# A second mixture of experts whose first 16 tiles are planned from 13 of 16 groups, with the last groups' routing among the tiles

**Profiler page.** How to read it: one execution, slowest core, us unless ns; L and a number is a source line. 1 busy time by engine, 2 the same in 40 slices (tenths; PEclk the granted TensorE clock), 3 DMA queues, 4 the chain that set the end, 5 groups by cost and what they waited for, 6 DMA issues and landing times. The chain is left out here.

```text
span 1814.9 us, 31895 instructions
## 1 busy us (share of the span) xinstructions
PE 1563.9 (86%) x9012; PEld 1294.3 (71%) x9012; DVE 1345.4 (74%) x3674; ACT 993.8 (55%) x2202; POOL 864.4 (48%) x823
## 2 busy tenths in 40 slices
PE   5899999999959992899999995988888639999970
PEld 3677777777747881788888884877777538888860
DVE  3566767676669983888888875799898528877764
ACT  2333232323237884777777774877677326666650
POOL 1135454545433004766666304488777525555550
PEclk9999999999889995999999996999899569999995
DMA  7865555555238872333333201121112146676638
GB/s 206 248 160 150 121 150 119 148 121 148 58 130 254 289 262 76 64 60 59 58 58 58 48 17 35 27 63 53 50 51 64 35 175 230 229 237 234 237 109 278
DMA packets 143064, 234.52 MB, mean 129 GB/s; under 512 B 21142, under 2 KB 77210, under 8 KB 137830
## 3 DMA queue, kind: packets, MB, share of 16 engines
q1 hardware_dynamic: 113878, 198.21, 37.8%
q0 software_dynamic: 28928, 33.87, 7.7%
q10 hardware_dynamic: 144, 1.11, 0.2%
HBM read 126.62 MB, written 91.53 MB: 120 GB/s over the span
## 5 line engine op out<-in xcount | busy, mean ns | idle before, releaser
L2624 POOL DMA_INDIRECT halves<-f_yr,f_xr x156 | 153.1, 981 | 153.5 <-DVE f_yr L2562 114.8
L1463 ACT ACTIVATE a_probs<-a_scores,a_top 128x128 f32<-128x128 f32 x512 | 163.7, 392 | 77.8 <-DVE a_top L1563 76.2
L401 POOL DMA_INDIRECT rows<-g_row,g_slot_i x128 | 130.8, 1022 | 149.7 <-DVE g_slot_i L381 115.4
L1652 POOL DMA_INDIRECT x_sb<-results,slot_at x104 | 162.1, 1559 | 33.3 <-issue 25.0
L1559 DVE SCALAR_TENSOR_TENSOR a_scores<-a_adj,a_w_edge,a_bank 128x128 f32<-128x128 f32 x512 | 143.1, 341 | 33.7 <-PE a_bank L118 33.5
L2301 POOL DMA_INDIRECT rows<-a_row,a_slot_i x128 | 126.9, 991 | 53.3 <-issue 48.2
L1371 PEld LDWEIGHTS a_bank<-a_v_ones,a_probsT 128*128 128x128 f32 x1024 | 125.3, 193 | 0.1
L1371 PE MATMUL a_bank<-a_v_ones,a_probsT 128*128 128x17 f32 x1024 | 124.4, 254 | 0.0
L116 PE MATMUL g_bank<-g_h_hi,g_conv_hi 128*128 128x512 f32 x272 | 120.9, 444 | 0.0
L116 PE MATMUL a_bank<-a_k_blocks,a_q_hi 128*128 128x512 f32 x192 | 115.6, 602 | 0.0
L117 PE MATMUL g_bank<-g_h_lo,g_conv_hi 128*128 128x512 f32 x272 | 115.0, 423 | 0.0
(11 more groups left out here) (414 smaller groups left out, 4858.1 us busy)
## 6 DMA issues: line engine op xcount, KB each, us to landing
f_wt<-w_dram SPq DMA_DIRECT2D x39, 1152.0 KB, 7.6
rows<-vacant SPq DMA_DIRECT2D x128, 260.0 KB
f_xr<-rows SPq DMA_DIRECT2D x78, 260.0 KB, 4.1
f_wt<-w_dram SPq DMA_DIRECT2D x39, 513.5 KB, 5.0
results<-f_yr SPq DMA_DIRECT2D x39, 256.0 KB, 4.3
w_dram<-g_split SPq DMA_DIRECT2D x32, 288.0 KB, 2.5
a_k_blocks<-a_k_split SPq DMA_DIRECT2D x128, 64.0 KB
a_k_blocks<-a_k_split SPq DMA_DIRECT2D x64, 128.0 KB
```

Source lines behind the costliest of these rows:

```text
L401: p.indirect_dma_start(rows, bass.IndirectOffsetOnAxis(ap=slot_i[:, par, k, b:b + 1], axis=0), row[:, par, b, k, :], None).then_inc(sent[p ...
L1463: i = a.activation(probs[:, u % 2, bass.ts(h, N)], src[:, bass.ts(h, N)], ACT.Exp, bias=top[:, u % 2, h:h + 1])
L1652: p.indirect_dma_start(x_sb[:, GB * g + b, :], None, io["results0"], bass.IndirectOffsetOnAxis(ap=c["slot_at"][:, at:at + 1], axis=0), com ...
L2624: p.indirect_dma_start(halves, bass.IndirectOffsetOnAxis(ap=tile_row(n, b, D + 1, D + 2).bitcast(U32), axis=0), yr[:, n % YR, b, :], None, ...
```

**Old kernel.**

| what | value |
|---|---|
| median of 3 runs | 1815.73 us (1811.65 to 1817.96) |
| the profiled execution | 1816.75 us, span 1814.9 us |
| TensorE busy over the span | 1563.9 us (86%) |
| VectorE busy | 1345.4 us (74%) |
| ScalarE busy | 993.8 us (55%) |
| GpSimd busy | 864.4 us (48%) |
| TensorE busy from 1437 to 1441 us | 0.00 of 4 us |
| TensorE busy from 1450 to 1464 us | 0.00 of 14 us |
| GpSimd busy from 1450 to 1464 us | 10.63 us, in 12 scatters |
| granted clock from 1410 to 1485 us | 0.50 to 0.51 |

**Reference program.**

```python
x = x + y @ wo.T                                   # end of the attention
flat = _rmsnorm(x, ln2_w).reshape(-1, Cx)          # 64 x 128 = 8192 rows of 128
probs = jax.nn.softmax(flat @ router_w.T, axis=-1)
tp, ti = jax.lax.top_k(probs, 2)                   # 2 of 8 experts
tp = tp / (jnp.sum(tp, axis=-1, keepdims=True) + 1e-09)
weights = jnp.sum(tp[..., None] * jax.nn.one_hot(ti, NE, dtype=flat.dtype), axis=1)
out = jnp.zeros_like(flat)
for e in range(NE):
    hh = jax.nn.silu(flat @ w1[e].T) * (flat @ w3[e].T)   # 341 wide
    out = out + weights[:, e:e + 1] * (hh @ w2[e].T)
return x + out.reshape(Bx, Tx, Cx)
```

**Change tried.** The two functions become one, `layer1`, with two blocks inside: the attention's loop stops after step 16 instead of 18. In step 15 VectorE plans 16 tiles from the counts of 13 groups (0 to 12), taking for each expert only tiles that are full. The attention's block ends when the last group has its statistics. The sends of groups 13, 14 and 15, the places of 14 and the whole routing of 15 are in the program of the mixture, at fixed places among its tiles, where the bank of the tiles' transposes is used for them. The other tiles are planned in units 16 to 19 (a unit is a third of a tile), and their rows are fetched once every scatter has landed. First and second rows have a semaphore each, for either parity. The buffers of fetched rows go from 8 to 7, and those of the split hidden values from 6 to 4; the `residual` addition goes from tiles 2 to 17 to tiles 16 to 31. The plan of `layer1_ffn` (13 vector operations) is replaced.

```diff
-            for g in range(NG - 4, NG + 3):
+            for g in range(NG - 4, NG + 1):
                 step(g, g % 2)
...
+        EARLY, EARLY_R = 16, NG - 4
+        sent = [[io["soft"][f"f1_sent{par}"], io["soft"][f"f1_twin{par}"]] for par in range(2)]
...
         def row_norm(a, r, par):
             a.wait_ge(sg["r_rstd"], r + 1)
             if has(r - 2):
-                a.wait_ge(sent[par], parity(r, par, 16 * 2 * GB))
+                a.wait_ge(sent[par][0], parity(r, par, 16 * GB))
...
         def row_twin(a, r, par):
             a.wait_ge(sg["r_rows"], r + 1)
+            if has(r - 2):
+                a.wait_ge(sent[par][1], parity(r, par, 16 * GB))
...
+        def counts(t, p_r, r):
+            t.wait_ge(sg["r_seen"], r + 2)
+            t.matmul(p_r[:, 2 * GB * E:2 * GB * E + E], c["ones"][:, :], seen[:, (r + 1) % 2, :],
+                     start=True, stop=True).then_inc(sg["counts"], 1)
+
+        def counted(v, p_r, n, less):
+            v.wait_ge(sg["counts"], n)
+            v.tensor_scalar(count[:, :], p_r[:, 2 * GB * E:2 * GB * E + E], less, None, ALU.subtract).then_inc(sg["plan"], 1)
+
+        def share_out(v, at, compare):
+            v.wait_ge(sg["plan"], at)
+            v.tensor_tensor(full[:, :, :], along(count[:, :], [128, E, 16]),
+                            plan[:, P_STEP:P_STEP + 16].unsqueeze(1).to_broadcast([128, E, 16]), compare).then_inc(sg["plan"], 1)
+            v.wait_ge(sg["plan"], at + 1)
+            v.tensor_reduce(tiles[:, :], full[:, :, :], AX.X, ALU.add).then_inc(sg["plan"], 1)
+            v.wait_ge(sg["plan"], at + 2)
+
+        def plan_early(v):
+            share_out(v, 1, ALU.is_ge)
+            v.tensor_tensor_scan(ends[:, :], plan[:, P_ONE:P_ONE + E], tiles[:, :], 0.0, ALU.mult, ALU.add)
+            v.tensor_scalar(delta[:, :], tiles[:, :], -1.0, None, ALU.mult).then_inc(sg["plan"], 1)
+            v.wait_ge(sg["plan"], 4)
+            v.tensor_scalar(reach[:, 1:E + 1], ends[:, :], float(EARLY), None, ALU.min).then_inc(sg["plan"], 1)
+            v.wait_ge(sg["plan"], 5)
+            v.tensor_tensor(taken[:, 0:E], reach[:, 1:E + 1], reach[:, 0:E], ALU.subtract).then_inc(sg["plan"], 1)
...
+                # attention, VectorE, end of step 15
+                if isinstance(g, int) and g - 3 == EARLY_R:
+                    plan_early(v)
+                    owners(v, 6, 0, EARLY)
+                    addresses(v, 9, 0, EARLY, 0.0)
...
+            # mixture, SyncE
+            if n == EARLY:
+                for k in range(2):
+                    q.wait_ge(sent[0][k], 16 * GB * NG // 2)
+                    q.wait_ge(sent[1][k], 16 * GB * NG // 2)
...
+            # mixture, TensorE
+            if n == 2:
+                t.wait_ge(sg["r_at_hot"], LAST)
+            if n == 4:
+                t.wait_ge(sg["r_xc"], NG)
+            if n == 5:
+                t.wait_ge(sg["r_logits"], NG)
+            if n == 6:
+                t.wait_ge(sg["r_at_hot"], NG)
+                t.wait_ge(sg["plan"], PLAN_A)
...
+                if k == 2 and n < 5:
+                    t.wait_ge(fs["xt_lo"], n + 2)
+                if u == 2:
+                    positions(t, p_front, LAST - 1, 0)
+                if u == 8:
+                    rows_in(t, p_front, LAST, 1)
+                if u == 11:
+                    route(t, p_front, LAST)
+                if u == 14:
+                    positions(t, p_front, LAST, 1)
+                    counts(t, p_front, LAST)
...
+            # mixture, ScalarE
+                if u == 2:
+                    row_exponent(a, LAST - 1)
+                if u == 6:
+                    row_norm(a, LAST, 1)
+                if u == 8:
+                    row_in(a, p_front, LAST)
+                    row_twin(a, LAST, 1)
+                if u == 13:
+                    row_exponent(a, LAST)
...
+            # mixture, VectorE
+                if u == 2:
+                    place(v, p_front, LAST - 1, 0)
+                if u == 11:
+                    order_experts(v, p_front, LAST)
+                if u == 12:
+                    choose(v, LAST, 1)
+                if u == 14:
+                    counted(v, p_front, 2, 0.0)
+                    place(v, p_front, LAST, 1)
+                if u == 16:
+                    plan_late(v, PLAN_A)
+                if u == 17:
+                    owners(v, PLAN_A + 4, EARLY, NTILE)
+                if u == 19:
+                    addresses(v, PLAN_A + 7, EARLY, NTILE, taken[:, 0:1])
...
+            # mixture, GpSimd
+            row_scale(p, LAST)
+            send(p, LAST - 2, 0, 8)
+            send(p, LAST - 1, 0, 8)
+            store(0)
+            store(1)
+            store(2)
+            send(p, LAST, 0, 4)
+            store(3)
+            send(p, LAST, 4, 8)
+            for n in range(4, NTILE):
+                store(n)
```

More of the change, by code:

```diff
@@ L1673, in _, with layer1 @@
                 step(g, g % 2)
-def rope_attention(nc, io, x_sb, x2_sb, c):
+def layer1(nc, io, x_sb, x2_sb, c):
     H = 4
@@ L1687, in sb @@
         def sb(name, shape, dt=F32):
[L1688 to L1713, removed]
+            return ctx.enter_context(nc.sbuf_tensor("l1_" + name, shape, dt))
+        bank = [ctx.enter_context(nc.psum_tensor(f"l1_bank{i}", [128, W], F32)) for i in range(8)]
+        EARLY, EARLY_R = 16, NG - 4
         seen, rows = c["seen"], io["rows"]
@@ L1729, in rope_attention @@
         slot_now, slot_i = sb("slot_now", [128, 2, GB]), sb("slot_i", [128, 2, 2, GB], U32)
-        sg = {n: ctx.enter_context(nc.semaphore("a1_" + n)) for n in """weights zeroed_v zeroed_p hi split stats pairs squared mean_var
+        plan = c["plan"]
+        count, full, tiles, ends = sb("count", [128, E]), sb("full", [128, E, 16]), sb("tiles", [128, E]), sb("ends", [128, E])
+        taken, reach, delta = sb("taken", [128, E + 1]), sb("reach", [128, E + 1]), sb("delta", [128, E])
+        past, past_end = sb("past", [128, NTILE, E]), sb("past_end", [128, NTILE, E])
+        owner, begin, expert = sb("owner", [128, NTILE]), sb("begin", [128, NTILE]), sb("expert", [128, NTILE])
+        w_at, x_at = sb("w_at", [128, NTILE], U32), sb("x_at", [128, NTILE], U32)
+        sg = {n: ctx.enter_context(nc.semaphore("l1_" + n)) for n in """weights zeroed_v zeroed_p hi split stats pairs squared mean_var
             spread rstd shift base xn xT xc xc_hi xc_lo proj proj_a proj_b rot q_hi q_lo k_hi k_lo kb v_out v s_out top exp
@@ L1734, in rope_attention @@
             r_xT r_xc r_logits_out r_logits r_rank r_hot r_chosen r_chosen_sum r_of_hot r_best r_below r_ex r_pos r_seen r_at_hot
[L1735 to L1738, removed]
+            r_slot r_slot_i r_total r_den r_inv r_gate counts plan x_at w_at""".split()}
+        PLAN_A = 11
+        sent = [[io["soft"][f"f1_sent{par}"], io["soft"][f"f1_twin{par}"]] for par in range(2)]
         fronts = {n: sg["r_" + n] for n in ("stats", "pairs", "squared", "mean_var")}
-        loads = [(proj_raw, io["proj1"]), (w_v, io["w_v1"]), (w_o, io["w_o1"]), (cos, io["cos"]), (sin, io["sin"]),
-                 (causal_raw, io["causal"])]
         def parity(r, par, per):
@@ L1757, in graph @@
             return x[:, bass.ds(GB * g + b, 1), :].rearrange("p a d -> p (a d)")
[L1759 to L1787, removed]
@@ new lines, in plan_late, with owners @@
+        def plan_late(v, at):
+            share_out(v, at, ALU.is_gt)
+            v.tensor_tensor(count[:, :], tiles[:, :], taken[:, 0:E], ALU.subtract)
+            v.tensor_tensor(delta[:, :], taken[:, 1:E + 1], tiles[:, :], ALU.subtract).then_inc(sg["plan"], 1)
+            v.wait_ge(sg["plan"], at + 3)
+            v.tensor_tensor_scan(ends[:, :], plan[:, P_ONE:P_ONE + E], count[:, :], 0.0, ALU.mult, ALU.add).then_inc(sg["plan"], 1)
+        def owners(v, at, lo, hi):
+            m = hi - lo
+            v.wait_ge(sg["plan"], at)
+            v.tensor_tensor(past[:, 0:m, :], ends[:, :].unsqueeze(1).to_broadcast([128, m, E]),
+                            along(plan[:, P_TILE:P_TILE + m], [128, m, E]), ALU.is_le).then_inc(sg["plan"], 1)
+            v.wait_ge(sg["plan"], at + 1)
+            v.tensor_tensor(past_end[:, 0:m, :], past[:, 0:m, :], delta[:, :].unsqueeze(1).to_broadcast([128, m, E]),
+                            ALU.mult).then_inc(sg["plan"], 1)
+            v.tensor_reduce(owner[:, lo:hi], past[:, 0:m, :], AX.X, ALU.add).then_inc(sg["plan"], 1)
@@ new lines, in addresses @@
+        def addresses(v, at, lo, hi, start):
+            m = hi - lo
+            v.wait_ge(sg["plan"], at)
+            v.tensor_reduce(begin[:, lo:hi], past_end[:, 0:m, :], AX.X, ALU.add)
+            v.tensor_scalar(expert[:, lo:hi], owner[:, lo:hi], E - 1.0, 128.0, ALU.min, ALU.mult).then_inc(sg["plan"], 1)
+            v.wait_ge(sg["plan"], at + 1)
+            v.scalar_tensor_tensor(begin[:, lo:hi], begin[:, lo:hi], start, plan[:, P_TILE:P_TILE + m], ALU.add, ALU.add)
```

(131 more changed lines are left out.)

1375 lines of the change are left out of this document (643 added, 732 removed).

**Predicted.** The bound was taken to be a hole in TensorE's work between the attention and the second mixture. 30 us gained, 13 given back and 5 from split semaphores make 22 us, so 1794 us, range 1781 to 1806.

**After the run.** The edit saved 1.4% of the run time.

The changed kernel took 1790.17 us in the median (1783.62 to 1795.69, 4 runs) against 1816.83 us before. The ratio is 0.9857 with a 95% interval of 0.9815 to 0.9900. Run again beside other kernels, it took 1790.88 us against 1813.31 us, ratio 0.9870 (0.9850 to 0.9890). That is 26.7 us less in the first set of runs and 22.4 us less in the second. The profiled execution spans 1791.6 us, 23.3 us less than before.

A forecast was written before the change was run, and what follows sets the result against it.

The forecast's parts named there:

- the stalls by VectorE: Among the tiles: the last groups' woven routing on VectorE, 79% busy there, leaves about 5 us of stalls.
- The split of the semaphores: In the attention: removes a 2.0 us wait from each group; counted at 5 us in all, VectorE being near its limit.
- The hole: Between attention and second mixture, where TensorE lacks work: first product near 1451 us instead of 1481.0, 30 us gained.
- The step from one block to the next: From the attention block's end, near 1440.2 us, to the first fetch: some 3 to 5 us for the barrier.
- The way to the first product: From the first fetch of a tile's rows to the first weight product: 7.0 us.
- What the tiles give back: Among the tiles: VectorE stalls, table loads and routing products woven in cost 11 us of the gain.
- table loads: On ScalarE among the tiles: two changes between exponential and Silu, 1.28 us a load, about 3 us.
- routing products: On TensorE among the tiles: products of the woven routing add 3 us.
- The early plan: On VectorE in step 15 of the attention: planning from 13 groups adds about 2 us.
- The rival: Tiles 2 to 6: woven routing holds them up, clock at half; costs over 35 us, near 1822 us; chance of slower 0.03.

**Why the prediction was right.**

The prediction said 1794 us, 22 us less than before. The kernel took 1790.17 us, 26.7 us less than before, and 22.4 us less when both were run again. The sum came out, but one of its steps failed, the stalls by VectorE, and it came out because other costs of about the same size stood in its place. **The main cause of the gain is that the scatters of the last groups, and the wait for them, no longer stand between the attention and the first tile.** With routing and scatters all put back in front of the tiles and nothing else changed, the first fetch came 28.65 us after the attention's last statistics and the kernel took 1805.2 us. With only the 16 scatters of the last two groups let in among the tiles, it came after 12.48 us and the kernel took 1793.8 us, although the tiles were no longer than with nothing woven (282.43 against 282.28 us). From the statistics to TensorE's last transpose the two differ by 13.6 us (318.04 and 304.41). That is most of the 19.3 us by which the change shortens this stretch (320.92 to 301.63 us). In the timed runs it is 11.4 us (1805.2 to 1793.8), the largest part of some 22 us. The split of the semaphores is the next with 5.2 us.

**The hole.** The prediction counted 30 us: a fetch 3 to 5 us after the attention's end, and 7.0 us from the fetch to the first product. The profile gives 30.85 us, put together otherwise: 1.36 us to the fetch, 8.80 us from there. The step from one block to the next was priced too high. The way to the first product was priced too low: the loads of rows and weights were alone before and now run beside scatters of the last groups. With no scatters beside them it took 7.01, 7.11 and 7.24 us in three kernels, with them 7.65 to 9.50 us in five profiles of four kernels. The two kernels that differ only in the 16 scatters show it alone, 7.11 and 9.50 us, in one profile each. These are the DMA queues between the first fetch and the first product, SyncE's loads (q1) and GpSimd's scatters (q0), with packets, MB and share of the 16 engines' time, first before the change, then after it:

```profile
q1 hardware_dynamic: 454, 1.95, 81.9%
...
q1 hardware_dynamic: 489, 2.26, 77.7%
q0 software_dynamic: 107, 0.24, 7.1%
```

The Trainium skill, page "Trainium Kernel Development and Optimization", section "Key Constraints", says that transfers issued from different queues run on the same 16 DMA engines and interleave; the trace agrees, with both queues' packets in this stretch.

**What the tiles give back.** The prediction counted 11 us among the tiles: 5 us of stalls by VectorE, 3 us of table loads, 3 us of routing products. The tiles took 291.47 us in place of 279.91, which is 11.56 us. The sum was right to 0.6 us, but its parts were not the ones named, so that closeness is luck. The routing products take 2.2 us in the timeline (the transposes 0.60 us, the logits 0.96, the places 0.3 and 0.4). The 3 us for the table loads were 1.28 us for each of two changes, but there are four loads among the tiles, 5.1 us of ScalarE's time. With the exponentials of two groups replaced by Silu (their gates are then computed with the wrong function) the four loads were gone, and the tiles were 3.0 us shorter than in the first profile of the changed kernel and 1.9 us than in the second. That kernel also had a wait of 1.44 us for weights that the changed kernel doesn't have, so the loads cost 3.3 to 4.5 us (an estimate). The size came out near, the count of loads did not.

**The step that failed is "about 5 us of stalls" by VectorE's woven routing:** with the table loads gone, one stall of 1.22 us behind VectorE's work remained. Two things that the prediction didn't price make up for it. One is 2.4 us that the tiles are longer with nothing woven at all (282.28 against 279.91), in a kernel that has the late plan, fewer buffers and the moved residual addition. It is neither idle time of TensorE (1.16 us against 1.15) nor the clock: the same products take longer all along the stage. These are the low-part products over 204 us from the middle of it, before the change and with nothing woven (count, busy us, mean ns):

```profile
L117 PE MATMUL f_bank<-f_xt_lo,f_wt 128*128 128x512 f32 x173 | 67.5, 390 | 0.0
...
L117 PE MATMUL l_bank<-f_xt_lo,f_wt 128*128 128x512 f32 x172 | 67.9, 395 | 0.0
```

The late plan, which runs in four units of a third of a tile, can't be the cause of that; which other part of the change is was not tried. The other thing is the clock. The timeline of the changed kernel around the second stall:

```profile
1483.78 1.28 ACT L1850 ACT_TABLE_LOAD   x1
...
1485.07 0.23 ACT L1850 ACTIVATE l_ex<-l_below 128x36 f32<-128x36 f32 x1
...
1485.21 0.61 ACT L2609 ACTIVATE f_h_hi<-f_work 128x512 fp32r<-128x512 f32 x1
...
1485.84 1.28 ACT L2603 ACT_TABLE_LOAD   x1
...
1487.63 0.59 ACT L2615 ACTIVATE f_yt<-l_bank 128x512 f32<-128x512 f32 x1
...
1488.28 0.73 PE L2563 MATMUL l_bank<-ident,f_yt 128*128 128x128 f32 x4 [2.90 <-ACT f_yt L2615]
...
1489.60 0.63 PE L117 MATMUL l_bank<-f_xt_lo,f_wt 128*128 128x512 f32 x1
```

One exponential of 0.23 us costs ScalarE two table loads of 1.28 us. The copy of a finished tile stands behind them, TensorE waits 2.90 us for it (some 1.2 us of that stay without the loads), and its products then take 0.63 us where 0.40 us is usual, at a granted clock of 0.82 and 0.84 over the two windows of 5 us from 1485.5 us (full speed, 2.4 GHz, and half, 1.2 GHz, in turn). With the routing in front of the tiles TensorE has no stall after the first product, and its first two windows of 5 us read:

```profile
1461.04:1466.04 5.00, 5.00 (x16) 4.03 (x17) 1.27 (x2) 1.50 (x3) 3.78 (x5) 0.59 1.02 420
1466.04:1471.04 5.00, 5.00 (x25) 4.09 (x24) 3.88 (x7) 3.14 (x6) 3.78 (x5) 1.00 1.00 407
```

The 9.04 us that the woven routing costs are so about 4.2 us of TensorE idle, 2.2 us of products and 2.5 us of lower clock. The last is an estimate from the clock missing in the windows: the changed kernel has 0.50, 0.93, 0.82 and 0.84 in four windows of 5 us and 1.00 in the others, which is 4.55 us missing, and the kernel with the routing in front misses 0.41 of 5 us, 2.05 us. Of these 2.5 us, 0.8 lie in the first two windows and may be chance, since the second profile of the changed kernel has 0.60 and 1.00 there. That profile has the same idle time, 0.60 and 0.66 in two windows and 1.00 in the others, so 1.65 us of lower clock, and tiles that are 7.91 us longer than with the routing in front.

The Trainium skill, page "ScalarE: Activation LUTs", section "What ACT_TABLE_LOAD costs", gives about 1283 ns for the load and some 1380 ns more for a drain at each change of table. The load agrees with the 1.28 us here. The drain does not show: the first load starts 0.02 us behind the copy ahead of it and the exponential 0.01 us behind the load. The measurement decides, and 1.28 us was the right price of one load.

**The attention.** Two semaphores in place of one for first and second rows were counted at 5 us. With that part alone put into the kernel before, it took 1808.1 us against 1813.3 us, 5.2 us less (3.8 to 8.7 us by the interval), and in one profile of each the attention was 5.1 us shorter (341.96 against 347.08). The size held. The reason given, that VectorE is near its limit there, was not tested: it is busy 254 of 300 us in this stage, with the split and without. What the traces show is that the 21.9 us of waits in 200 us could not be had because the next cause, GpSimd's scale of the same rows, ended the waits little earlier: 18.0 us of them stayed. The profile of the changed kernel alone would have misled here, for it shows the attention only 2.0 us shorter, and with the split undone in it the stage did not move (345.10 against 345.06 us).

**The early plan.** Counted at 2 us, it runs on VectorE from 1417.05 to 1420.24 us in the changed kernel, 3.2 us, and the addition of the next group follows right behind it. The plan's way out of the hole was worth 5.35 us there but only 2.9 us over hole and tiles together (320.92 to 318.04 us), and with 3.2 us for the early plan nothing is left. The timed runs show no gain either: with the early plan and the split, in a kernel with the fewer buffers as well, the ratio is 0.9958 (0.9937 to 0.9980), with the split alone 0.9965 (0.9952 to 0.9979). So no gain of the early plan by itself can be seen; it is what lets scatters and routing move.

**Weaving the routing** too is worth little: 11.1 us won in the hole, 9.0 us lost among the tiles, 0.7 us won on the way to the first product. That is 2.8 us by the profiles, and the intervals of the timed runs (0.9850 to 0.9890 with it, 0.9881 to 0.9914 without) leave open whether there is a gain.

**The rival** ended on the slower side, near 1822 us, if the routing in program order held up tiles 2 to 6 and the clock stayed at half through them. Its mechanism was seen, but small: stalls of 1.2 and 2.9 us, 4.2 us of idle time in all in place of a stall at every step, and behind the longer one two windows of 5 us at 0.82 and 0.84.

**What to carry to other kernels.**

When a stage waits for a queue to drain, ask what its first piece of work really needs: here full tiles from 13 of 16 groups are enough, and moving only the scatters of the last two groups behind the start gave 13.6 us of the 19.3 us. Work woven into a stage that saturates one engine can be paid nearly in full (9.0 of 11.1 us here), and the operations that change ScalarE's table cost 3.3 to 4.5 us of that (an estimate), so they belong where the table changes anyway. A removed wait is worth at most the distance to the next cause that would have ended it: here 3.9 of 21.9 us of waits went in a stretch of 200 us, and the kernel took 5.2 us less. And a stage's length in one profile does not settle a question of 5 us.

**What the runs showed of the hardware.**

- The same code up to the last statistics was profiled three times, twice in the changed kernel and once without the table loads, and took 345.06, 339.64 and 340.74 us. Two kernels that differ only in the last two groups' steps took 345.02 and 345.03 us. Of the 5.42 us between the two profiles of the changed kernel, 3.3 us lie ahead of the first group's statistics (65.1 and 61.8 us from the stage's start). What decides was not found. The spread is as large as the effect of the split, so that effect had to come from the timed runs.
- TensorE's clock did not fall behind stalls of 1.2 us (1.00 in the window after, in the changed kernel near 1461 us and without table loads near 1482 us), nor behind one of 1.44 us (1.00 after 1520.7 us). Behind the stall of 2.9 us the products took 0.63 us in place of 0.40 us for some microseconds, in both profiles of the changed kernel.
